# A fifteenth split tile, three layer-1 sums moved to ScalarE, and one VectorE low in two operations: a feature-interaction tower on one core

## The edit

The first tile of a0 becomes a split tile (its high on ScalarE, its low on GpSimd behind b2's). The sums of the last 3 of a chunk's 16 rows in layer 1 are made by ScalarE, each with the relu as an activation that accumulates, ahead of the relu of the other 13 rows, which VectorE sums. VectorE's low of l0's first pair is made in two operations of one tile. The ring of low pairs has 2 buffers instead of 3, the ring of single highs 3 instead of 2. TensorE's order in layer 1, and ScalarE's order of the second half of the layer-0 sums, change.

```diff
--- before.py
+++ after.py
@@ -20,10 +20,11 @@
 
 L0 = [("l0", 0), "squares", ("l0", 1)]
 L1 = [("b", 0), ("b", 1), ("b", 2), ("a", 0), ("a", 1), ("a", 2), ("a", 3), ("b", 3)]
-L1_USES = [("b", 0), ("a", 0), ("b", 1), ("b", 3), ("b", 2), ("a", 1), ("a", 2), ("a", 3)]
-
-POOL_LOWS = {("b", 0): 2, ("b", 1): 2, ("b", 2): 2, ("l0", 1): 2}
+L1_USES = [("b", 0), ("b", 1), ("b", 3), ("b", 2), ("a", 0), ("a", 1), ("a", 2), ("a", 3)]
+
+POOL_LOWS = {("b", 0): 2, ("b", 1): 2, ("b", 2): 2, ("a", 0): 1, ("l0", 1): 2}
 DVE_LOWS = {("a", 1): 1, ("a", 2): 2, ("a", 3): 1, ("l0", 0): 2}
+ONE_BY_ONE = [("l0", 0)]
 SPLIT = {u: POOL_LOWS.get(u, DVE_LOWS.get(u)) for u in L0 + L1 if u in POOL_LOWS or u in DVE_LOWS}
 SPLIT_TILES = sum(SPLIT.values())
 SPLIT_AT = {u: sum(list(SPLIT.values())[:n]) for n, u in enumerate(SPLIT)}
@@ -40,10 +41,11 @@
 FIRST += [(h, (k, j)) for h in range(HALVES0) for k in "ba" for j in (2, 3)]
 FIRST_SLOTS = 6
 WARM = 5
+DVE_SUMS = 13
 RING_WHOLE = 4
 RING_CUT = 3
-PARTS = 3
-SINGLES = 2
+HIGHS, LOWS = 3, 2
+HIGH_ONES, LOW_ONES = 3, 2
 SQUARE_MOVES = 3 * GROUPS
 BANK = 512
 BANKS = COLS // BANK
@@ -79,10 +81,10 @@
         back = sb("back", [128, BACK, COLS])
         whole = [sb(f"whole{r}", [128, PAIR, COLS]) for r in range(RING_WHOLE)]
         cut = [sb(f"cut{r}", [128, PAIR, COLS]) for r in range(RING_CUT)]
-        high = [sb(f"high{r}", [128, PAIR, COLS], f32r) for r in range(PARTS)]
-        low = [sb(f"low{r}", [128, PAIR, COLS], f32r) for r in range(PARTS)]
-        high_one = [sb(f"high_one{r}", [128, 1, COLS], f32r) for r in range(SINGLES)]
-        low_one = [sb(f"low_one{r}", [128, 1, COLS], f32r) for r in range(SINGLES)]
+        high = [sb(f"high{r}", [128, PAIR, COLS], f32r) for r in range(HIGHS)]
+        low = [sb(f"low{r}", [128, PAIR, COLS], f32r) for r in range(LOWS)]
+        high_one = [sb(f"high_one{r}", [128, 1, COLS], f32r) for r in range(HIGH_ONES)]
+        low_one = [sb(f"low_one{r}", [128, 1, COLS], f32r) for r in range(LOW_ONES)]
         squares = cut[RING_CUT - 1][0:FIELDS, 1, :]
         squares_full = sb("squares_full", [128, PER_GROUP * DIM])
         squares_high = sb("squares_high", [128, PER_GROUP * DIM], f32r)
@@ -250,12 +252,19 @@
                 return cut[place(cut_units, RING_CUT, c, unit)[0]]
             return whole[place(whole_units, RING_WHOLE, c, unit)[0]]
 
-        def parts(c, unit):
+        def high_of(c, unit):
             if SPLIT[unit] == PAIR:
-                r, last = place(cut_units, PARTS, c, unit)
-                return high[r], low[r], last
-            r, last = place(single_units, SINGLES, c, unit)
-            return high_one[r], low_one[r], last
+                r, last = place(cut_units, HIGHS, c, unit)
+                return high[r], last
+            r, last = place(single_units, HIGH_ONES, c, unit)
+            return high_one[r], last
+
+        def low_of(c, unit):
+            if SPLIT[unit] == PAIR:
+                r, last = place(cut_units, LOWS, c, unit)
+                return low[r], last
+            r, last = place(single_units, LOW_ONES, c, unit)
+            return low_one[r], last
 
         def cut_weights(unit):
             if unit[0] == "l0":
@@ -348,7 +357,8 @@
                     ).then_inc(done, 16)
 
             def low_part(c, unit):
-                h, l, last = parts(c, unit)
+                h, _ = high_of(c, unit)
+                l, last = low_of(c, unit)
                 if last:
                     pool.wait_ge(unit_used, count(order, c, last[1], last[0]))
                 pool.wait_ge(high_made, count(split_units, c, unit))
@@ -381,6 +391,7 @@
                     low_squares(ahead(c))
                 low_part(c, ("b", 1))
                 low_part(c, ("b", 2))
+                low_part(c, ("a", 0))
                 if exists(after(ahead(c))):
                     gather(after(ahead(c)))
                 if exists(ahead(c)):
@@ -565,18 +576,22 @@
                 dve.tensor_tensor(first_slot(h, unit), a, b, ALU.mult).then_inc(first_made, 1)
 
             def low_part(c, unit):
-                h, l, last = parts(c, unit)
+                h, _ = high_of(c, unit)
+                l, last = low_of(c, unit)
                 if last:
                     dve.wait_ge(unit_used, count(order, c, last[1], last[0]))
                 dve.wait_ge(high_made, count(split_units, c, unit))
                 n = SPLIT[unit]
-                dve.tensor_tensor(l[:, 0:n, :], made(c, unit)[:, 0:n, :], h[:, 0:n, :].bitcast(f32),
-                                  ALU.subtract).then_inc(dve_low_made, 1)
+                width = 1 if unit in ONE_BY_ONE else n
+                for e in range(0, n, width):
+                    op = dve.tensor_tensor(l[:, e:e + width, :], made(c, unit)[:, e:e + width, :],
+                                           h[:, e:e + width, :].bitcast(f32), ALU.subtract)
+                op.then_inc(dve_low_made, 1)
 
             def sums1(c):
                 dve.wait_ge(relu1_made, number(c) + 1)
-                dve.tensor_reduce(feats1[:, bass.ds(number(c) * CHUNK, CHUNK)],
-                                  acc1[:, :].rearrange("p (b d) -> p b d", d=DIM),
+                dve.tensor_reduce(feats1[:, bass.ds(number(c) * CHUNK, DVE_SUMS)],
+                                  acc1[:, 0:DVE_SUMS * DIM].rearrange("p (b d) -> p b d", d=DIM),
                                   mybir.AxisListType.X, ALU.add).then_inc(summed1, 1)
 
             dve.wait_ge(w0_in, 48)
@@ -657,7 +672,7 @@
 
             def high_use(c, unit, acc, start=False):
                 n = SPLIT[unit]
-                high_p, _, _ = parts(c, unit)
+                high_p, _ = high_of(c, unit)
                 pe.wait_ge(high_made, count(split_units, c, unit))
                 for e in range(n):
                     w_h, w_l = split_weights(w_high, unit)[:, e, :], split_weights(w_low, unit)[:, e, :]
@@ -668,7 +683,7 @@
 
             def low_use(c, unit, acc, stop=False):
                 n = SPLIT[unit]
-                _, low_p, _ = parts(c, unit)
+                low_p, _ = low_of(c, unit)
                 if unit in POOL_LOWS:
                     pe.wait_ge(pool_low_made, count(pool_lows, c, unit))
                 else:
@@ -693,16 +708,17 @@
                 high_use(c, ("b", 0), acc1, start=True)
                 high_use(c, ("b", 1), acc1)
                 low_use(c, ("b", 0), acc1)
-                whole_use(c, ("a", 0))
+                high_use(c, ("a", 0), acc1)
                 high_use(c, ("b", 2), acc1)
                 low_use(c, ("b", 1), acc1)
                 high_use(c, ("a", 1), acc1)
                 whole_use(c, ("b", 3))
                 low_use(c, ("b", 2), acc1)
+                low_use(c, ("a", 0), acc1)
                 low_use(c, ("a", 1), acc1)
                 high_use(c, ("a", 2), acc1)
+                low_use(c, ("a", 2), acc1)
                 high_use(c, ("a", 3), acc1)
-                low_use(c, ("a", 2), acc1)
                 low_use(c, ("a", 3), acc1, stop=True)
 
             for _ in range(WARM):
@@ -754,7 +770,7 @@
             act.dma_start(b1_sb[:, :], b1).then_inc(bias_in, 16)
 
             def high_part(c, unit):
-                h, _, last = parts(c, unit)
+                h, last = high_of(c, unit)
                 if last:
                     act.wait_ge(unit_used, count(order, c, last[1], last[0]))
                 act.wait_ge(unit_made, count(pairs, c, unit))
@@ -813,7 +829,12 @@
                     act.wait_ge(first_used, len(FIRST))
                 else:
                     act.wait_ge(unit_used, count(order, c, L1_USES[-1]))
-                act.activation(acc1[:, :], acc1[:, :], ACT.Relu, bias=b1_sb[:, 0:1]).then_inc(relu1_made, 1)
+                for b in range(DVE_SUMS, CHUNK):
+                    cols = acc1[:, b * DIM:(b + 1) * DIM]
+                    act.activation(cols, cols, ACT.Relu, bias=b1_sb[:, 0:1],
+                                   accum_out=feats1[:, bass.ds(number(c) * CHUNK + b, 1)])
+                n = DVE_SUMS * DIM
+                act.activation(acc1[:, 0:n], acc1[:, 0:n], ACT.Relu, bias=b1_sb[:, 0:1]).then_inc(relu1_made, 1)
 
             act.wait_ge(w0_in, 48)
             act.activation(w0_sq_parts[0:FIELDS, :], w0_sq_sb, ACT.Copy)
@@ -855,15 +876,16 @@
                 if exists(ahead(c)):
                     square(ahead(c))
                 high_part(c, ("b", 2))
+                high_part(c, ("a", 0))
                 if exists(after(c)):
                     sums0(after(c), 0, CHUNK // 2)
                 high_part(c, ("a", 1))
-                if exists(after(c)):
-                    sums0(after(c), CHUNK // 2, CHUNK)
                 high_part(c, ("a", 2))
                 if exists(ahead(c)):
                     lift(ahead(c))
                 high_part(c, ("a", 3))
+                if exists(after(c)):
+                    sums0(after(c), CHUNK // 2, CHUNK)
                 if exists(after(c)):
                     spread_b(after(c))
```

## The computation

```python
e = jnp.stack([tbl_0[ids[:, 0]], ...], axis=1)      # 1024 x 32 x 64
for i in range(2):                                  # x0 = e, h = e at first
    z = jnp.einsum('bhd,bmd->bhmd', h, x0).reshape(batch, H * M, dim)
    out = jax.nn.relu(jnp.einsum('bcd,oc->bod', z, Ws[i]) + bs[i][None, :, None])
    ...                                             # layer 0: half goes on as h, half to the result
z = jnp.sum(result, axis=-1)
h = jnp.maximum(jnp.concatenate([z, dense_ctx], axis=1) @ W_top1 + b_top1, 0.0)
h = jnp.maximum(h @ W_top2 + b_top2, 0.0)
y = h @ W_top3
```

## The kernel as it stood

| | |
|---|---|
| median of 3 runs | 1988.37 us (1986.85 to 1991.04) |
| profiled execution, its own time | 1988.56 us |
| its span | 1986.9 us |
| TensorE busy | 1966.5 us, 99% |
| VectorE busy | 1912.3 us, 96% |
| ScalarE busy | 1720.4 us, 87% |
| GpSimd busy | 1503.9 us, 76% |
| chain that ended last | 98% TensorE |
| GpSimd's low waiting for VectorE's low, 800 to 1600 us | 134.3 us in 27 waits |

### Its profile

How to read it: one execution, slowest core, us unless ns; L and a number is a source line. 1 busy time by engine, 2 the same in 40 slices (tenths; PEclk the granted TensorE clock), 3 DMA queues, 4 the chain that set the end, 5 groups by cost and what they waited for, 6 DMA issues and landing times.

```text
span 1986.9 us, 27215 instructions
## 1 busy us (share of the span) xinstructions
PE 1966.5 (99%) x7096; PEld 1336.0 (67%) x7096; DVE 1912.3 (96%) x976; ACT 1720.4 (87%) x3220; POOL 1503.9 (76%) x891
## 2 busy tenths in 40 slices
PE   7999999999999999999999999999999999999999
PEld 3667667667667677676676676676676676676664
DVE  5999999999999999999999999999999999999982
ACT  4898898898898898988988988988988988988972
POOL 4687787787787787787787787787887887877850
PEclk9999999999999999999999999999999999999999
DMA  7554544554544544544544544544544545545520
GB/s 258 181 185 177 199 176 178 195 174 179 201 172 174 209 172 172 209 173 172 206 175 174 206 174 174 205 174 175 205 173 177 196 177 181 188 178 188 190 77 0
DMA packets 103105, 355.08 MB, mean 179 GB/s; under 512 B 23537, under 2 KB 64529, under 8 KB 78898
## 3 DMA queue, kind: packets, MB, share of 16 engines
q1 hardware_dynamic: 93842, 344.90, 46.2%
q0 software_dynamic: 8192, 8.40, 2.7%
q10 hardware_dynamic: 1056, 1.59, 0.2%
HBM read 313.25 MB, written 16.78 MB: 166 GB/s over the span
## 4 chain that ended last, share of the span: by engine, by line
PE 98%; ACT 1%; DMA 1%; POOL 0%; issue 0%; DVE 0%; SPq 0%; POOLq 0%; DVEq 0%; ACTq 0%
PE acc L649 95%; PE acc L638 1%; PE h_a L742 1%; PE acc L742 1%; PE h_b L742 1%; ACT high L762 0%; DMA front<-x_twice 0%; ACT acc L806 0%; POOL low L357 0%; DMA gath<-in_tables,rows_sb 0%; ACT h_b L780 0%; DMA ids_sb<-in_ids 0%; ACT h_a L797 0%; PE acc L644 0%; DMA x_twice<-gath 0%
## 5 line engine op out<-in xcount | busy, mean ns | idle before, releaser
L357 POOL TENSOR_TENSOR low<-cut,high 128x1024 fp32r<-128x1024 f32 x504 | 1198.1, 2407 | 362.8 <-DVE low L573 303.1
L762 ACT ACTIVATE high<-cut 128x2048 fp32r<-128x2048 f32 x378 | 720.3, 1923 | 58.7 <-PE acc L649 47.6
L649 PE MATMUL acc<-whole,w_sb 128*128 128x512 f32 x1512 | 679.2, 592 | 0.0
L649 PE MATMUL acc<-high,w_high 128*128 128x512 f32 x1512 | 495.8, 409 | 3.1 <-ACT high L762 3.1
L649 PEld LDWEIGHTS acc<-whole,w_sb 128*128 128x128 f32 x1512 | 285.9, 189 | 286.5 <-issue 271.2
L649 PE MATMUL acc<-high,w_low 128*128 128x512 f32 x1512 | 468.7, 391 | 0.0
L649 PE MATMUL acc<-low,w_high 128*128 128x512 f32 x1512 | 458.7, 425 | 1.4 <-POOL low L357 1.4
L649 PEld LDWEIGHTS acc<-low,w_high 128*128 128x128 f32 x1512 | 284.1, 188 | 114.0 <-issue 47.4
L649 PEld LDWEIGHTS acc<-high,w_high 128*128 128x128 f32 x1512 | 284.8, 188 | 91.7 <-issue 31.1
L649 PEld LDWEIGHTS acc<-high,w_low 128*128 128x128 f32 x1512 | 284.4, 188 | 62.6
L345 POOL DMA_INDIRECT gath<-in_tables,rows_sb x256 | 254.0, 992 | 69.8 <-issue 60.7
(11 more groups left out here) (64 smaller groups left out, 1421.2 us busy)
## 6 DMA issues: line engine op xcount, KB each, us to landing
front<-x_twice SPq DMA_DIRECT2D x126, 1024.0 KB, 5.4
back<-x_twice SPq DMA_DIRECT2D x63, 2048.0 KB, 9.0
x<-x_twice SPq DMA_DIRECT2D x63, 512.0 KB, 3.8
x_twice<-gath SPq DMA_DIRECT2D x126, 128.0 KB, 1.7
squares_parts<-squares_high SPq DMA_DIRECT2D x504, 32.0 KB
squares_parts<-squares_low SPq DMA_DIRECT2D x252, 32.0 KB
gath<-in_tables,rows_sb POOLq DMA_INDIRECT x256, 5.9
front<-x_twice SPq DMA_DIRECT2D x4, 512.0 KB, 6.9
```

What stands on the lines that cost most here:

```text
L357: op = pool.tensor_tensor(l[:, e, :], made(c, unit)[:, e, :], h[:, e, :].bitcast(f32), ALU.subtract)
L649: last = pe.matmul(acc[:, cols], w, x[:, cols], start=start, stop=stop)
L762: act.activation(h[:, 0:n, :], made(c, unit)[:, 0:n, :], ACT.Copy).then_inc(high_made, 1)
```

## Expected

TensorE bounds the kernel before, VectorE (29.65 us a chunk) after. The gain of 0.3 us a chunk, 19 us in all, less 2 us for jitter and a longer end, gives 1971 us, 1963 to 1983 in 8 cases of 10.

## On the chip

Run time stayed within half a per cent, down by 0.26%.

The changed kernel takes 1982.34 us (1981.54 to 1986.95 in 7 runs) against 1988.37 us before: ratio 0.9974, 95% interval 0.9964 to 0.9983. It is faster by 6 us; 17 us were forecast.

A forecast was written before the change was run, and what follows sets the result against it.

The forecast's parts named there:

- an allowance: Whole run: 2 us allowed for jitter and for a longer end.
- The prices on TensorE and VectorE: Per chunk: TensorE falls from 29.95 to 29.6 us by the fifteenth split tile, VectorE to about 29.65 us.
- an estimate of VectorE's work: VectorE's chunk of 29.95 us before the change: estimated to hold 29.8 us of work.
- the forecast 0.2 us more: VectorE's layer-1 sum: three sixteenths of the 1.13 us reduction moved away save 0.2 us a chunk.
- The term of GpSimd: GpSimd, each chunk: the added low takes 2.4 us, half of the 5 us it waits for VectorE's low.
- It just fits: ScalarE, each chunk: 1.8 us net added work goes into 2.1 us idle ahead of the relu and shorter waits.
- The rival that I named: ScalarE's work and two low buffers close a ring through GpSimd: over 0.4 us a chunk, 1996 us; slower given 0.09.
- a loss of 0.06 us: VectorE, each chunk: cutting one low in two adds about 0.06 us of start cost.

## Review

### Why the forecast was right in its direction and wrong in its size

The forecast said: TensorE falls to 29.6 us a chunk, VectorE to 29.65 us, VectorE becomes the limit, and 63 chunks give 19 us (17 with an allowance), since ScalarE's added 1.8 us and GpSimd's added 2.4 us fit into their waits. The kernel came out 6 us faster, 1982.34 us. A low is the rest of a tile that VectorE or GpSimd subtracts, a high is the rounded tile that ScalarE makes.

**The prices on TensorE and VectorE were right.** The same sixteen instructions of TensorE took 6.08 us before and after, and one chunk of TensorE in the changed kernel with hardly a wait in it took 29.60 us (from 1026.11 to 1055.71). With ScalarE's three sums left out every chunk of the steady part took 29.65 us, the forecast VectorE chunk, though that rested on an estimate of VectorE's work; with all sums on VectorE it took 29.85 us, the forecast 0.2 us more.

**The term of GpSimd was mis-sized.** The step said that GpSimd takes 2.4 us of the 5 us that it waits for VectorE. The added low also pushed its four gathers, three of which began ahead of VectorE's lows before, into the time of these lows. There a gather takes up to 1.97 us instead of 0.95, and from the first gather's start to the last one's end it is 6.7 us, or 7.5 in the third chunk, instead of the 4.8 us before. So GpSimd took 2.4 + 1.9 us of the 5, or 2.4 + 2.7: 0.57 us stayed in two chunks of three, none in the third. The forecast had no term for the gathers.

**"It just fits" on ScalarE was wrong once GpSimd had no room.** ScalarE's wait ahead of the relu fell from 2.1 us a chunk to at most 0.7, and that is too little to take up a delay from another engine.

**The cause of the missing gain is a ring of delays through all four engines.** In every third chunk GpSimd's gathers start behind the begin of VectorE's lows, VectorE waits 0.44 us for the low that GpSimd makes behind the gathers, ScalarE and TensorE are late behind it, and ScalarE's late high pushes GpSimd again. The chunks take 29.66, 29.79 and 30.19 us, a mean of 29.86 instead of 29.65: 0.21 x 63 = 13 us of the forecast 19 go there. What is left is the step from the 29.97 us of the kernel before to 29.86, 0.10 x 63 = about 6 us, as measured. That the ring needs two engines was shown by taking either away: with GpSimd's added low cut to a sixteenth the kernel took 1974.25 us (mean chunk 29.70), with ScalarE's three sums left out 1974.56 us (29.65). Neither kernel has a chunk of 30.2 us in the middle of its run. By these medians the ring costs 8 us; at the same mean granted clock, 0.999, the kernel without the sums took 1970.36 us in its one such execution, the changed kernel 1981.54 and 1981.77, so 11 us.

**The move of the three sums brought nothing.** With all sixteen sums back on VectorE, and the rest of the change kept, the kernel took 1982.97 us: VectorE's chunk is 0.2 us longer, 29.85 us, and no chunk has the wait of the third one.

**The rival that I named was near, but not this.** It had a ring through ScalarE, GpSimd and two low buffers, at over 0.4 us in every chunk. The ring came through ScalarE and GpSimd, in every third chunk. The low buffers had no part that the trace shows: GpSimd's lows waited for VectorE's low and for ScalarE's high, in no case for TensorE to release a buffer. No run put the third buffer back, so this rests on the trace alone.

**The low cut in two, which I booked as a loss of 0.06 us, is what keeps the change a gain.** With VectorE's low of the first layer-0 pair in one operation again, the kernel took 1992.88 us, slower than before (ratio 1.0023, 1.0012 to 1.0034), as the gather beside it took 3.04 us instead of 1.96 and VectorE waited 0.3 us in nearly every chunk. The Trainium skill, page "SBUF — State Buffer", section "Who interferes with whom", says that a VectorE instruction with two inputs in SBUF contends with a GpSimd instruction that reads SBUF, and that one with at most one such input, outside the 2-port modes, does not. This case agrees: a product, whose first input lies in PSUM, leaves a gather at 0.94 us that began 0.07 us behind its start, and the lows, with both inputs in SBUF, stretch it to 1.9 and 3.04. The same section tells of a probe in which `tensor_tensor` did not stall a DMA, and infers as the reason that descriptors need only the write side; here the indirect gather, which takes its row numbers from SBUF, was stretched, and the measurement decides.

### What to carry to other kernels

When work is put into an engine's idle time, price what it pushes as well as what it adds: the operations behind it may land beside another engine's work and get longer, as the gathers did from 0.95 to 1.9 us. Where four engines are busy about 90% or more, add up the slack around each ring of waits and not engine by engine; a pattern over several chunks in the starts of one operation shows a ring that closes only now and then, and a mean hides it. A long operation that blocks another engine can be worth cutting, even at a small price in starts: here 10.5 us, from 1992.88 to 1982.34.

### What was not expected of the hardware

An indirect gather on GpSimd is held up by VectorE's subtractions with both inputs in SBUF until the operation that runs at its start has ended. It takes 0.95 us alone; 1.88 us where 0.99 us were left of an operation of 2.2 us; 1.97 us where it began 0.07 us behind the start of one of 1.13 us; and 3.04 us where it began 0.07 us behind the start of one of 2.2 us.
